# Where the history loads change back from pairs of steps to single steps: half 26 or half 22

**Profile.** One profiled execution on the slowest core, in us unless ns is written; L12 is line 12 of the kernel. 1 busy time (PEld: TensorE's weight loads), 2 busy tenths in 40 slices (PEclk: granted clock), 3 DMA queues, 4 the chain that ended last, 5 costly groups with the idle time before them and its releaser, 6 DMA issues.

```text
span 270.0 us, 13034 instructions
## 1 busy us (share of the span) xinstructions
PE 230.1 (85%) x5876; PEld 160.9 (60%) x5876; DVE 233.8 (87%) x145; ACT 90.2 (33%) x267; POOL 84.2 (31%) x165
## 2 busy tenths in 40 slices
PE   4779498889949899888988989888988999889995
PEld 3355276666626566656755666556755666666664
DVE  6769498999939999999999999999999999999861
ACT  4431322324340343434323243434324243433321
POOL 9011033051510515151432415151431415151510
PEclk9999799999997999999999999999999999999999
DMA  7999999999999999999999999999999999999800
GB/s 235 410 431 422 422 422 420 428 431 423 448 423 425 429 432 436 436 429 432 425 436 425 425 432 432 432 440 429 432 426 413 425 415 432 424 431 424 338 6 12
DMA packets 8506, 107.91 MB, mean 400 GB/s; under 512 B 944, under 2 KB 1584, under 8 KB 3120
## 3 DMA queue, kind: packets, MB, share of 16 engines
q1 hardware_dynamic: 8208, 107.22, 93.8%
q10 hardware_dynamic: 288, 0.55, 0.6%
HBM read 107.24 MB, written 0.52 MB: 399 GB/s over the span
## 4 chain that ended last, share of the span: by engine, by line
issue 51%; POOL 26%; PE 8%; ACT 6%; DMA 3%; POOLq 2%; DVE 1%; ACTq 1%; SPq 0%
POOL sums L222 7%; POOL att L215 7%; POOL sums L226 5%; PE ps_at L486 5%; ACT w_all L276 3%; DMA hist<-history 3%; POOL sums L228 3%; ACT msk_f L269 2%; POOL att L213 2%; POOL sums L230 2%; PE ps_score L438 2%; POOL msk_rest L205 1%; PE ps_c L446 1%; DVE turned L356 1%; PE ps_c L471 1%
## 5 line engine op out<-in xcount | busy, mean ns | idle before, releaser
L384 DVE STREAM_TRANSPOSE turned<-hist 128x3072 f32<-128x3072 f32 x62 | 206.8, 3335 | 0.0
L438 PE MATMUL ps_score<-hist,g_cols 128*32 128x200 f32 x2048 | 102.9, 341 | 16.2 <-SPq L151 9.2
L446 PE MATMUL ps_c<-turned,w_all 128*32 128x256 f32 x1536 | 97.7, 386 | 1.4 <-ACT w_all L276 1.3
L438 PEld LDWEIGHTS ps_score<-hist,g_cols 128*32 128x32 f32 x2048 | 68.6, 111 | 38.0 <-SPq L151 8.8
L446 PEld LDWEIGHTS ps_c<-turned,w_all 128*32 128x32 f32 x1536 | 51.5, 112 | 32.6 <-ACT w_all L276 6.4
L276 ACT ACTIVATE w_all<-ps_at 32x224 f32<-32x224 f32 x126 | 44.1, 350 | 32.6 <-PE ps_at L486 31.5
L283 ACT COPY raw<-ps_score 128x200 f32<-128x200 f32 x32 | 10.5, 327 | 123.6 <-PE ps_score L438 123.6
L213 POOL TENSOR_TENSOR att<-raw,msk_rest 128x32 f32<-128x32 f32 x32 | 8.0, 251 | 120.4 <-ACT raw L283 120.4
L352 DVE STREAM_TRANSPOSE turned_rest<-hist 128x128 f32<-128x128 f32 x64 | 18.7, 293 | 23.7 <-SPq L151 12.9
L486 PE MATMUL ps_at<-const,att 128*32 128x32 f32 x1792 | 22.5, 199 | 15.2 <-POOL att L215 14.4
L486 PEld LDWEIGHTS ps_at<-const,att 128*32 128x32 f32 x1792 | 18.9, 110 | 22.0 <-POOL att L215 21.3
(11 more groups left out here) (53 smaller groups left out, 78.3 us busy)
## 6 DMA issues: line engine op xcount, KB each, us to landing
hist<-history SPq DMA_DIRECT2D x18, 3200.0 KB, 15.1
hist<-history SPq DMA_DIRECT2D x23, 1600.0 KB, 15.3
hist<-history SPq DMA_DIRECT2D x10, 800.0 KB, 16.4
msk<-mask SPq DMA_DIRECT2D x1, 1500.0 KB, 12.2
tgt_t<-target_t ACTq DMA_DIRECT2D x1, 448.0 KB, 4.0
out<-tgt_t SPq DMA_DIRECT2D x1, 448.0 KB, 4.0
w_s<-weights SPq DMA_DIRECT2D x1, 128.0 KB, 2.4
msk<-mask SPq DMA_DIRECT2D x1, 100.0 KB, 11.3
```

The source lines that it names most:

```text
L384: nc.vector.transpose(turned[:, s].rearrange("p n j c -> p n (j c)"), hist[:, p * STEPS + s].rearrange("p r t l -> p (r t) l")[:, :, 0:MAI ...
L438: op = nc.tensor.matmul(ps_score[u][t * COLS:(t + 1) * COLS, 0:L], g_cols[:, p, t, s * PAIRS + r, :], hist[:, p * STEPS + s, r, t], start= ...
L446: nc.tensor.matmul(ps_c[u][t * COLS:(t + 1) * COLS, 0:CU], w_all[:, u, j, t].rearrange("p g r -> p (g r)"), turned[:, 2 * u:2 * u + 2, bas ...
```

**Starting point.**

| what | value |
|---|---|
| median of 3 runs | 271.34 us (270.59 to 271.95) |
| profiled execution, its own time | 271.76 us |
| profiled execution, span | 270.0 us |
| TensorE busy | 230.1 us (85%) |
| VectorE busy | 233.8 us (87%) |
| ScalarE, GpSimd busy | 90.2 us (33%), 84.2 us (31%) |
| load queue, share of the 16 DMA engines | 93.8% |
| read from HBM | 107.24 MB, 399 GB/s over the span |
| loads of history: 3200 KB, 1600 KB, 800 KB | 18, 23, 10 |

**Computes.**

```python
# target (2048, 64), history (2048, 200, 64), mask (2048, 1, 200); W_q, W_k, W_v (64, 128), W_o (128, 64)
Q = target_item @ W_q
K = jnp.einsum('bld,da->bla', history_sequence, W_k)
V = jnp.einsum('bld,da->bla', history_sequence, W_v)
scores = jnp.einsum('ba,bla->bl', Q, K) / SCALE
scores = scores * mask[:, 0, :].astype(scores.dtype)
attention = jax.nn.relu(scores)
out = jnp.einsum('bl,bla->ba', attention, V)
out = out @ W_o + target_item
```

**Patch.** The first half that is again loaded in single steps is 22 instead of 26. The constant is used in two places of the loop that loads (L176 and L180): halves 22 to 25 are issued by `load_half` instead of `load_pair`, and their steps are announced by the loads themselves.

```diff
-FIRST_PAIR, FIRST_SINGLE = 8, 26
+FIRST_PAIR, FIRST_SINGLE = 8, 22
```

**Forecast.** Loads were taken to bound the kernel where the change acts, TensorE's backlog its tail. Of 4 x 0.35 = 1.4 us, part perhaps lost to a floor, 1.1 us was taken: 271.34 - 1.1 = 270.2 us, range 269.2 to 271.5.

**After the run.** New time over old: 0.9961, so close to no change.

| | before | after |
|---|---|---|
| median | 271.24 us (270.59 to 271.95, 6 runs) | 270.27 us (270.04 to 270.49, 6 runs) |
| ratio, 95% interval | | 0.9961 [0.9946, 0.9977] |
| profiled execution, its own time | 271.76 us | 270.49 us |
| profiled execution, span | 270.0 us | 268.7 us |
| loads of 3200 KB, 1600 KB, 800 KB | 18, 23, 10 | 14, 30, 12 |

The change won 0.97 us by the medians and 1.06 us by the ratio (0.0039 x 271.24).

What follows compares the result with a forecast made beforehand.

Steps and rivals of the forecast that it cites:

- The likeliest class, within 0.5%: Whole kernel: time within 0.5% of before, chance 0.56, against 0.37 for faster and 0.07 for slower by over 0.5%.
- the tail is not bound by loads but by TensorE's backlog: After 210.27 us: TensorE no longer waits for loads and works off what pairs left, scores 3.5 us after the announcement.
- the backlog melts by 0.35 us per half, 1.4 us in all: Tail after the pairs: 7.6 - 7.25 = 0.35 us per half, begun four halves sooner, 4 x 0.35 = 1.4 us.
- part of the 1.4 us may meet a floor, 0.3 us: Kernel's end: the last loads may bind again and take part of the 1.4 us, leaving 1.1 us.
- some 2 us could be won before the loads bind again: Kernel's end: last load lands about 255.1 to 256.2 us, last step's scores start at 257.66, so at most some 2 us.
- single transfers are slower by 0.3 us over four halves: Loads of halves 22 to 25: 427 GB/s against 431 for pairs, 0.3 us, counting only if the last landing becomes the bound.

**Why the prediction was right, and where its terms were off.**

Main cause of the outcome: a half loaded as one pair is announced only as a whole, some 3.8 us after its first step could be there (estimate: half of the 7.60 us of a pair; single steps landed 3.85 us apart, at 249.00 and 252.85 us). So TensorE was behind at the end of the pairs: the second step's scores began 3.5 us after the pair was announced (213.81 and 210.27 us). As long as pairs come, they hold TensorE at 7.60 us per half; once the steps are announced one by one it works through its backlog at its own pace, 7.32 us per half, and saves 0.28 us on each. With the change it begins four halves sooner: from the first scores of half 21, the last pair of the changed kernel, to the last turn of the attention weights it took 79.58 us and before 80.70, 1.12 us less, and the median fell from 271.24 to 270.27 us. With the four halves in the changed kernel's single transfers, but announced as pairs, the kernel took 271.37 us beside 271.12 us of the kernel before: the gain was gone. Nor is it the earlier issue of the loads: with VectorE alone held back they were issued early, and four whole halves landed in 30.82 us, beside 30.79 us with the late issue.

- The predicted time was 270.2 us and 270.27 was measured; the range held it. The likeliest class, within 0.5%, was the measured one (ratio 0.9961 [0.9946, 0.9977]).
- That the tail is not bound by loads but by TensorE's backlog: shown. With VectorE alone held back in these halves the kernel took 270.22 us beside 271.12, so the gain stayed; with TensorE held back and VectorE not, the stretch took 81.10 us instead of 79.58 (the kernel's whole time, 274.18 us, also holds a late start that was not meant). "TensorE's own pace" holds short waits: ahead of each turn of the weights it idles 0.16 to 0.80 us for what GpSimd makes from the scores. So 7.32 us is the pace of the chain through TensorE, ScalarE and GpSimd; which of them would have to be faster was not tested.
- That the backlog melts by 0.35 us per half, 1.4 us in all: too large. The 7.25 us per half were read from 210.27 to 253.78 us, between the start of scores that had waited for a load and the start of scores that had not, and the first window of that stretch is a short one (14.2 us, the others 14.6 to 14.7). Read between like instructions, the turns of the attention weights at 223.98 and 253.26 us, TensorE's own pace is 29.28 / 4 = 7.32 us per half, and 4 x (7.60 - 7.32) = 1.1 us. With single steps only from half 30 on, the kernel was 1.0 us slower by the medians than with 26 (272.51 beside 271.53 us) and 1.2 us by the ratio (1.0044), and the stretch 1.15 us longer (81.85 and 80.70 us): the same size.
- That part of the 1.4 us may meet a floor, 0.3 us: the floor took nothing here. In the changed kernel TensorE met a landing once, at 252.87 us, and the last half still took 7.30 us, as before (7.29): the 1.1 us were all taken. The forecast of 1.1 us came out right because this deduction made up for the too large rate, and that is luck.
- That some 2 us could be won before the loads bind again: too much. The last landing was estimated at 255.1 to 256.2 us; in the changed kernel VectorE was released by it only just before 256.69 us. And what binds first is not the last step but the one before it, the first of the last half, whose scores start with its landing in the changed kernel, at 252.87 us. With single steps from half 18 on the kernel took 270.62 us beside 271.12: TensorE waited for the first step of each of the last four halves (from 230.54 us on), and no more was won than by the change. So the floor lies at about this change's gain.
- That single transfers are slower by 0.3 us over four halves, and that this counts only where the landing is the bound: right. With TensorE in step with the loads four halves took 30.79 us as single transfers and 30.42 us as pairs, 0.37 us more. In the changed kernel this cost did not appear, because TensorE ran on its backlog.

**What to carry to other kernels.**

A large transfer that is announced as a whole costs nothing while the loads set the pace, but it leaves its consumers late by part of a transfer, and they can only make that up at the difference between their pace and that of the small transfers that follow. Where that difference is small, the return to small announcements must come many transfers ahead of the end: backlog divided by difference. Here that is 3.8 us by 7.70 - 7.32 = 0.38 us, ten halves (estimate), so half 22 of 32, and TensorE did meet the landings in the tenth half with 22 and waited from the eleventh on with 18. No earlier, since past that point the landings are the bound and small transfers only delay them. (The 0.28 us above is another difference, from the pace of the pairs: it is what each half moved over is worth.) To read an engine's own pace from a timeline, measure between two like instructions that both lie inside the stretch without waits, over whole rounds of the loop.

**What the runs showed of the hardware.**

Writing out the last three of TensorE's eight loop rounds made the kernel 12.4 us slower than the kernel before (283.56 beside 271.12 us; with the change and an added wait of TensorE for whole halves in it, which together were worth about 0.4 us in the kernel with the loop kept, 81.10 beside 80.70 us of the stretch). TensorE stopped up to 1.74 us in the middle of groups of matmuls, and the instruction queue moved 0.39 instead of 0.11 MB. That the engine ran ahead of its instructions' arrival is the likely reason. The trace fits it: nine instruction transfers of 16 KB begin between 204 and 255 us, and each of TensorE's seven stops of over 0.6 us in this stretch ends 2.2 to 2.7 us after the start of one, as at 206.49 us after the transfer of 204.1, and at 220.55 us after that of 217.9. But it was not tested apart: no kernel had only the rounds written out. The Trainium skill, "Runtime: NRT & Kernel Launch", section "Instruction fetch mechanics", says that straight-line code is fetched ahead and that the cost of crossing a block is mostly hidden; if fetching is the reason, this run does not agree with it for a TensorE that issues matmuls back to back beside a full load queue. Writing out two of VectorE's rounds, which have few and long instructions, cost nothing (270.22 us).
